# A graph-attention layer on one core: another order of the first two tiles, and the high half of W taken on VectorE

**Profile.** How to read it: one execution, slowest core, us unless ns; L and a number is a source line. 1 busy time by engine, 2 the same in 40 slices (tenths; PEclk the granted TensorE clock), 3 DMA queues, 4 the chain that set the end, 5 groups by cost and what they waited for, 6 DMA issues and landing times.

```text
span 474.0 us, 9235 instructions
## 1 busy us (share of the span) xinstructions
PE 450.3 (95%) x3970; PEld 395.8 (84%) x3970; DVE 373.5 (79%) x443; ACT 406.6 (86%) x340; POOL 1.0 (0%) x7
## 2 busy tenths in 40 slices
PE   6978893999999999999999999999999999999996
PEld 5636782988989898989898989989898989898984
DVE  6966868797888888787878797988888787878232
ACT  3947989899999999999999999999999999999200
POOL 0000000000000000000000000000000000000000
PEclk9887997999999999999999999999999999999999
DMA  8444209899696979888889888795969889868400
GB/s 299 168 173 184 91 1 177 178 161 218 133 214 136 192 184 162 195 168 168 180 187 177 180 169 210 128 240 121 200 169 173 187 149 204 167 98 170 90 12 11
DMA packets 197175, 76.12 MB, mean 161 GB/s; under 512 B 188160, under 2 KB 194304, under 8 KB 194576
## 3 DMA queue, kind: packets, MB, share of 16 engines
q1 hardware_dynamic: 197136, 75.55, 74.2%
HBM read 26.21 MB, written 2.13 MB: 60 GB/s over the span
## 4 chain that ended last, share of the span: by engine, by line
PE 87%; ACT 7%; DVE 4%; issue 1%; DMA 1%; SPq 0%; ACTq 0%
PE u_ps L302 23%; PE u_ps L301 23%; PE u_ps L300 22%; PE f_ps L314 9%; PE tp L282 7%; ACT e L436 2%; PE tp L255 1%; PE tp L324 1%; ACT e L420 1%; ACT wt L395 1%; ACT wt L444 1%; ACT rows L452 1%; DVE stats L536 1%; DMA wt<-in_x_dram 1%; DVE wt L619 1%
## 5 line engine op out<-in xcount | busy, mean ns | idle before, releaser
L300 PE MATMUL u_ps<-wt,h_hi 128*128 128x256 f16 x1024 | 279.3, 273 | 1.4 <-DVE wt L619 1.4
L302 PE MATMUL u_ps<-wt,h_lo 128*128 128x256 f16 x1024 | 279.3, 273 | 0.0
L301 PE MATMUL u_ps<-wt,h_hi 128*128 128x256 f16 x1024 | 279.3, 273 | 0.0
L613 DVE CUSTOM_DVE_ANT_0 e<-e,adj_sb 128x2048 f32<-128x2048 f32 x64 | 146.1, 2284 | 15.1 <-ACT e L420 15.1
L629 DVE SCALAR_TENSOR_TENSOR rows<-e,rows 128x2048 f16<-128x2048 f32 x45 | 103.1, 2292 | 41.2 <-ACT rows L452 41.2
L436 ACT ACTIVATE e<-e,neg_max 128x2048 f32<-128x2048 f32 x64 | 127.5, 1992 | 1.2 <-DVE neg_max L613 1.2
L420 ACT ACTIVATE e<-dst_rows,src_col 128x2048 f32<-128x2048 f32 x63 | 125.6, 1993 | 1.2 <-DMA dst_rows<-dst_dram 1.2
L300 PEld LDWEIGHTS u_ps<-wt,h_hi 128*128 128x128 f16 x1024 | 100.3, 98 | 13.2 <-issue 1.6
L301 PEld LDWEIGHTS u_ps<-wt,h_hi 128*128 128x128 f16 x1024 | 100.3, 98 | 11.7
L302 PEld LDWEIGHTS u_ps<-wt,h_lo 128*128 128x128 f16 x1024 | 100.2, 98 | 11.7
L452 ACT ACTIVATE rows<-e 128x2048 f16<-128x2048 f32 x45 | 86.0, 1912 | 1.4
(11 more groups left out here) (60 smaller groups left out, 113.1 us busy)
## 6 DMA issues: line engine op xcount, KB each, us to landing
adj_sb<-in_adj_dram SPq DMA_DIRECT2D x16, 1024.0 KB, 5.6
dst_rows<-dst_dram SPq DMA_DIRECT2D x3, 1024.0 KB, 6.3
x_out<-in_x_dram SPq DMA_DIRECT2D x16, 128.0 KB, 2.8
out_dram<-x_out SPq DMA_DIRECT2D x16, 128.0 KB, 2.0
wt<-in_x_dram SPq DMA_DIRECT2D x3, 512.0 KB, 6.5
wt<-rows SPq DMA_TRANSPOSE x90, 4.5
rows<-in_L_gnn_W_dram SPq DMA_DIRECT2D x2, 512.0 KB, 9.7
wt<-in_L_gnn_a_dram SPq DMA_DIRECT2D x1, 1024.0 KB, 10.3
```

Of the source, the lines that this page charges most:

```text
L300: pe.matmul(u_ps[:, p, f, :], h_parts[0], w_parts[0], start=(c == 0), stop=False)
L301: pe.matmul(u_ps[:, p, f, :], h_parts[0], w_parts[1], start=False, stop=False)
L302: last = pe.matmul(u_ps[:, p, f, :], h_parts[1], w_parts[0], start=False, stop=(c == TILES - 1))
L613: nc.vector.tensor_tensor_reduce(e[:, h, :], e[:, h, :], adj_sb[:, t % 2, :], -1.0, FLT_MAX, ALU.add, ALU.min, neg_max[:, h:h + 1]).then_i ...
```

**Old kernel.**

| | us |
|---|---|
| median of 3 runs | 476.81 (476.19 to 476.84) |
| profiled execution | 476.02 |
| its span in the trace | 474.0 |
| TensorE busy | 450.3 (95%) |
| ScalarE busy | 406.6 (86%) |
| VectorE busy | 373.5 (79%) |
| mean granted TensorE clock | 0.978 of full |

**Computes.**

```python
# x [2048, 256], adj [2048, 2048], W [256, 4*256], a [4, 512, 1], all float32
h  = relu(layernorm(x))
ht = (h @ W).reshape(N, 4, 256).transpose(1, 0, 2)
src = einsum('hnd,hd->hn', ht, a[:, :256, 0])
dst = einsum('hnd,hd->hn', ht, a[:, 256:, 0])
e   = leaky_relu(src[:, :, None] + dst[:, None, :], 0.01) + adj[None]
out = x + (softmax(e) @ ht).mean(axis=0)
```

**Modification.** Six things are done, all in the first two tiles; the rest of the diff only rewrites counts and branches that come out as before (`turns(t, h)` is t for heads 0 to 2, so head 1 of tile 1 is turned by DMA before and after).

- 44 idle matmuls run ahead of the wait for `src_ready`, in place of 32 behind it; 12 in place of 16 stand behind head 1.
- ScalarE: `leaky(0, 2)` ahead of `exp(0, 1)`.
- VectorE: `scores(0, 2)` and both first `lo_head` ahead of `find_w_max`, and `find_w_scale` behind `lo_head(0, 2)`; the matmul that spreads the maximum stands behind the sums of the first pair's first half.
- The high half of W: from ScalarE at the end of tile 0 to VectorE behind `scores(1, 2)`.
- VectorE in tile 1: `lo_rows(1, 0)` ahead of, and `lo_w` behind, `scores(1, 2)` and `lo_rows(1, 1)`.
- `final_products(0, 0)` from tile 0, ahead of the last sums, to tile 1, behind head 3's transposes; its `output(0, 0)` to tile 2.

```diff
+            stay_busy(44, idle_ps)
             pe.wait_ge(src_ready, 2)
-            stay_busy(32, idle_ps)
             transpose_head(0, 0)
             pe.wait_ge(dst_copied, 2)
             stay_busy(8, u_ps[:, 1, 0, :])
             transpose_head(0, 1)
-            stay_busy(16, u_ps[:, 1, 0, :])
-            pe.wait_ge(w_max_ready, 1)
-            pe.matmul(f_ps[:, 0, 0:P], w_max[:, :].to_broadcast([P, P]), ident[:, :], start=True,
-                      stop=True).then_inc(w_max_spread, 1)
+            stay_busy(12, u_ps[:, 1, 0, :])
             pe.wait_ge(h_split, BATCHES)
             weighted_sum(0, 0, 0, first)
             transpose_head(0, 2)
             weighted_sum(0, 0, 0, second)
+            pe.wait_ge(w_max_ready, 1)
+            pe.matmul(f_ps[:, 0, 0:P], w_max[:, :].to_broadcast([P, P]), ident[:, :], start=True,
+                      stop=True).then_inc(w_max_spread, 1)
             transpose_head(0, 3)
             weighted_sum(0, 0, 1, every)
             weighted_sum(0, 1, 0, every)
-            final_products(0, 0)
             weighted_sum(0, 1, 1, every)
             for t in range(1, TILES):
                 weighted_sum(t, 0, 0, every)
                 transpose_head(t, HEADS - 1)
+                if t == 1:
+                    final_products(0, 0)
                 final_products(t - 1, 1)
...
             leaky(0, 1)
             exp(0, 0)
+            leaky(0, 2)
             exp(0, 1)
-            leaky(0, 2)
             hi_head(0, 0)
             hi_head(0, 1)
...
             hi_head(0, 3)
-            hi_w()
...
+            def hi_w():
+                dve.wait_ge(scale_step, 4)
+                nc.vector.tensor_scalar(w16[:, 0], w_sb, w_scale[:, 0:1], None, ALU.mult).then_inc(w_hi_ready, 1)
...
             scores(0, 1)
+            scores(0, 2)
+            lo_head(0, 0)
+            lo_head(0, 1)
+            scores(0, 3)
             find_w_max()
-            lo_head(0, 0)
-            scores(0, 2)
-            lo_head(0, 1)
-            find_w_scale()
-            scores(0, 3)
             scores(1, 0)
             lo_head(0, 2)
+            find_w_scale()
             lo_head(0, 3)
             for t in range(1, TILES):
                 scores(t, 1)
+                lo_rows(t, 0)
+                if t > 1:
+                    lo_head(t - 1, HEADS - 1)
+                    if t == 2:
+                        output(0, 0)
+                    output(t - 2, 1)
+                scores(t, 2)
+                if t == 1:
+                    hi_w()
+                lo_rows(t, 1)
                 if t == 1:
                     lo_w()
                     invert_sums(0)
-                lo_rows(t, 0)
-                if t > 1:
-                    lo_head(t - 1, HEADS - 1)
-                    output(t - 2, 1)
-                scores(t, 2)
-                lo_rows(t, 1)
                 lo_u(t - 1, 0)
                 scores(t, 3)
...
-                output(t - 1, 0)
+                if t > 1:
+                    output(t - 1, 0)
```

More of the change, by code:

```diff
@@ L49, in group, with turns @@
         return 2 * (sum(len(pe_heads(s)) for s in range(t)) + list(pe_heads(t)).index(h))
+    def turns(t, h):
+        return sum(h not in pe_heads(s) for s in range(t + 1))
     ctx = ExitStack()
@@ L189, in turn @@
                 for part, halves in enumerate((hi_of_rows, lo_of_rows)):
-                    sp.wait_ge(halves[h], t)
+                    sp.wait_ge(halves[h], turns(t, h))
                     sp.dma_start_transpose(wt[:, t % 2, part, h], rows16[:, h, part]).then_inc(turned[h], 16)
@@ L220, in _ @@
                     load_x(t)
-                for h in range(2, TURNED):
-                    turn(t, h)
+                turn(t, 2)
                 if t + 2 < TILES:
@@ L294, in weighted_sum @@
                         else:
-                            pe.wait_ge(turned[h], TURN_INC * t)
+                            pe.wait_ge(turned[h], TURN_INC * turns(t, h))
                     wait(pe, u_split, sums_before(t - 1, p) + 1)
@@ L370, in _ @@
             weighted_sum(0, 1, 0, every)
-            final_products(0, 0)
             weighted_sum(0, 1, 1, every)
             for t in range(1, TILES):
-                for h in range(TURNED, HEADS - 1):
-                    transpose_head(t, h)
                 weighted_sum(t, 0, 0, every)
                 transpose_head(t, HEADS - 1)
+                if t == 1:
+                    final_products(0, 0)
                 final_products(t - 1, 1)
@@ L418, in leaky @@
                     else:
-                        act.wait_ge(lo_of_rows[h], t - 1)
+                        act.wait_ge(lo_of_rows[h], turns(t - 1, h))
                 nc.scalar.activation(e[:, h, :], dst_rows[:, h, :], ACT.Prelu,
@@ L448, in hi_rows @@
                 act.wait_ge(exp_done, HEADS * t + h + 1)
-                wait(act, turned[h], TURN_INC * (t - 1))
+                wait(act, turned[h], TURN_INC * turns(t - 1, h))
                 if t == 1 and h == 2:
@@ L459, in hi_u @@
                     u_hi_done, 1)
-            def hi_w():
-                act.wait_ge(scale_step, 4)
-                nc.scalar.activation(w16[:, 0], w_sb, ACT.Copy, scale=w_scale[:, 0:1]).then_inc(w_hi_ready, 1)
             root(0)
@@ L507, in _ @@
                 exp(t, 2)
-                if TURNED == 3:
-                    hi_rows(t, 2)
+                hi_rows(t, 2)
                 if t + 1 < TILES:
                     leaky(t + 1, 0)
-                if TURNED == 2:
-                    hi_head(t, 2)
                 exp(t, 3)
@@ L627, in lo_rows @@
             def lo_rows(t, h):
-                dve.wait_ge(hi_of_rows[h], t)
+                dve.wait_ge(hi_of_rows[h], turns(t, h))
                 nc.vector.scalar_tensor_tensor(rows16[:, h, 1], e[:, h, :], W_SCALE, rows16[:, h, 0], ALU.mult,
@@ L700, in _ @@
                     invert_sums(0)
-                lo_rows(t, 0)
-                if t > 1:
-                    lo_head(t - 1, HEADS - 1)
-                    output(t - 2, 1)
-                scores(t, 2)
-                lo_rows(t, 1)
                 lo_u(t - 1, 0)
                 scores(t, 3)
-                if TURNED == 3:
-                    lo_rows(t, 2)
-                output(t - 1, 0)
+                lo_rows(t, 2)
+                if t > 1:
+                    output(t - 1, 0)
                 if t + 1 < TILES:
                     scores(t + 1, 0)
-                if TURNED == 2:
-                    lo_head(t, 2)
                 lo_u(t - 1, 1)
```

**After the run.** Change in run time: -0.95%.

| | before | after |
|---|---|---|
| median, runs taken in turn (us) | 476.50 (475.85 to 476.84) | 472.03 (471.52 to 473.15) |
| ratio, with its 95% interval | | 0.9905 (0.9884 to 0.9927) |
| profiled execution, its span | 476.02, 474.0 | 471.52, 469.6 |
| TensorE busy | 450.3 | 451.7 |
| mean granted TensorE clock | 0.978 | 0.985 |

A forecast was written before the change was run, and what follows sets the result against it. TensorE was taken to bound the kernel from about 80 us on. The first sum of tile 1 comes 8.4 us earlier, less 1.3 and 1.7 gives 5.4, cut to 4.6: 472.2 us predicted, range 470.2 to 474.8.

The forecast's parts named there:

- its figure for a turn: Tile 1, DMA turn of head 1's low rows: 3 to 4.5 us from the rows' end to the first sum.
- The main cause: Tile 0, TensorE's 7.2 us stall ahead of the first final products: the remaining sums of tile 0 would run in it.
- Tile 0 gets on about 2 us earlier: Tile 0: head 1's split ends at about 49, not 51.89, and ScalarE's last split about 2 us earlier.
- ScalarE begins tile 1 about 4 us earlier, 2 of them from W: Start of tile 1 on ScalarE: about 4 us earlier, with 1.99 us of W gone from ScalarE.
- The rows of head 1 in tile 1 come first: Tile 1, VectorE: head 1's low rows end near 75.3, not 78.85, with W's high half costing at most about 2.3 us.
- The first sum of tile 1 near 79.5: Start of tile 1's sums on TensorE: near 79.5, where before near 87.9, so 8.4 us earlier.
- What is given back: TensorE in tile 1: 1.31 us for the moved final products and about 1.7 for the low clock behind the new gap.
- The last step, 0.8 us off for ScalarE's slack: Whole kernel: ScalarE has about 1 us of slack a tile and moves by 4 alone, so 5.4 became 4.6.
- the old start put 0.2 late: First sum of tile 1 in the kernel before: taken to start near 87.9 us.

**Why the prediction was right.**

It was right in the way, in the size, and in what the gain is made of. The start of tile 1 was forecast too early and a limit was taken off that did not bind; these two nearly cancelled. One of the reasons that it gave for the earlier start of tile 0, and its figure for a turn, were misread from the trace.

**The main cause.** TensorE stood still for 7.2 us ahead of the first final products, while the last sum of tile 0, 5.2 us of work that was ready, stood behind them. The changed kernel does that sum in the gap, and brings forward the rows that set the start of tile 1; that start moved from 87.74 to 80.58 us of the span. It takes both. With the products moved alone, the kernel took 475.89 us (ratio to before 0.9972, interval 0.9957 to 0.9987), since tile 1 waited 5.7 us for a turn of rows that had come no earlier. With all but that move, it took 476.01 (0.9980, 0.9965 to 0.9995), since the products then waited 7.9 us. With both it took 472.03 (0.9905, 0.9884 to 0.9927).

**Tile 0 gets on about 2 us earlier: right in size, one reason wrong.** The prediction gave two reasons: the maximum of W leaves the way of head 0's low half, and the idle matmuls start earlier. The maximum was in nobody's way there. VectorE was done with it at 41.41 us in the kernel before, and stood idle for 3.64 us until ScalarE had the high half ready:

```profile
45.06 2.36 DVE L619 SCALAR_TENSOR_TENSOR wt<-tp,wt 128x1024 f16<-128x1024 f32 x2 [3.64 <-ACT wt L444]
```

ScalarE waited for head 0's transposes, and these for 32 idle matmuls that began only at 37.06. With the idle matmuls ahead of the wait the transposes start at 38.88 for 42.93, and that low half at 43.03 for 45.06. The trace thus puts the gain on the idle matmuls and on the order that follows them; they were not tried alone.

**ScalarE begins tile 1 about 4 us earlier, 2 of them from W: near.** It began 3.4 us earlier (64.79 to 61.35). Of what is missing, 0.5 us went to a cost that the prediction did not have: the changed kernel's TensorE waited 2.7 us in head 1's transposes of tile 0, its granted clock fell to 0.50, and the next eight transposes took 1.55 us for 1.08. With the stall ahead of tile 1 filled by idle matmuls, the same start of tile 0 had a wait of 1.7 us there and a clock of 1.00, and ScalarE took 26.8 us from its leaky scores of head 1 to tile 1, for 27.2 in the changed kernel and 30.8 before: the full 4 us.

**The rows of head 1 in tile 1 come first: right.** Their low half was forecast to end near 75.3 instead of 78.85; it ended at 75.41. The high half of W took VectorE 1.28 us where at most 2.3 were allowed, and that made up for ScalarE's 3.4 instead of 4. That W lies on ScalarE's side of the chain was shown: with this half of W back on ScalarE alone, the turn landed 2.0 us later and the kernel took 474.53 us for 472.03 (ratios 0.9957 and 0.9905). The Trainium skill, "VectorE: DVE Perf Modes", section "The perf-mode tier table (the rule you actually need)", gives for 2048 elements of float32 in SBUF 1227 ns to `tensor_scalar` and 2293 to `tensor_tensor`. The trace agrees: the high half, a `tensor_scalar`, took 1.28 us, and the low half, another operation but with two tensors as well, 2.35.

**The first sum of tile 1 near 79.5: this step was off, by 1.1 us.** The turn of the low rows landed at 80.49, 5.1 us behind its source, where 3 to 4.5 were forecast. The forecast took its figure from a row that ends at 88.31, 3.2 us behind the last source of the six turns before. But that row is the sync engine's: it ends when the last turn has been issued, and not when it has landed. Of the six, the last alone is (start, us)

```profile
85.18 3.13 SPq L191 DMA_TRANSPOSE wt<-rows  x1
```

The turn of head 1's low rows took 4.39 us in the changed kernel from the start of its issuing to its landing (the median of all 90 turns is 4.5), so by an estimate from these the sum could start no earlier than 79.9 behind rows that end at 75.41. The other 0.7 us is a collision: the sync engine was issuing the turn of the high rows, from 73.11 to 76.05, when the low rows were ready at 75.41, and began on theirs at 76.10. That issuing had taken only 1.74 us for the same rows in the kernel before; why it took 2.94 here is not shown.

**What is given back: right.** 1.31 us for the moved products was forecast and is what the chain shows (2.62 for 24 matmuls). For the low clock behind the new stall 1.7 was forecast; the sum behind it took 6.66 us for 5.24, so 1.4. With the stall filled by idle matmuls it took 5.23. The final products took 2.72 us behind the stall in the kernel before and 1.31 later, so one of the two levels of the clock is twice the other. The Trainium skill, "TensorE: Matmul & The Clock Gate", section "What's actually happening", names two states, 1.2 and 2.4 GHz, and the trace agrees.

**The last step, 0.8 us off for ScalarE's slack: wrong here.** The prediction cut its net of 5.4 to 4.6, since ScalarE would come forward by less than TensorE. In the changed kernel TensorE waited for nobody from the start of tile 1 to the end of the last sum. The measured sum is 7.16 (87.74 to 80.58), less 1.31, less 1.42: 4.43 us, which is the whole gain. The term was not without ground, but the engine and the size were others. In the changed kernel VectorE's split sum ended at 101.49, 0.6 us before the first products of tile 1 needed it at 102.09. With the clock's 1.4 us won back as well, TensorE met that limit, waited 0.7 us, and kept 0.5 of the 1.4.

So the late start (1.1 too little) and the limit that did not bind (0.8 too much taken off), with 0.3 less for the clock and the old start put 0.2 late, set a gain of 4.6 beside a measured 4.5. What was understood is the order of the waits; that the total came this near is luck.

**Still open.** How much of the start's gain (idle matmuls earlier, the maximum of W later) shows in the time: with the old start alone put back the kernel took 472.98 us against 472.03, with intervals that overlap; the traces put it at 1.2 us. Its parts were not tried apart, and neither was VectorE's new order in tile 1 by itself.

**What to carry to other kernels.**

When the engine that sets the time waits inside its own queue, ask what stands behind the wait and is ready: moving the waiting piece back is worth the ready work only if what comes after that work is ready too, so price the next wait before counting the first one. Here each half of the change was worth 0.2 to 0.3% and both together 0.95%. A stall also costs the low clock behind it (1.4 to 2.0 us here for stalls of 3.9 to 7.9 us), and filling it pays only up to the next engine's limit.

**What the runs showed of the hardware.**

- Issuing a turn by DMA held the sync engine for 1.3 to 3.5 us in the changed kernel, and the next one was not begun before that, though its rows were ready: 0.7 us late in the changed kernel (rows ready at 75.41, begun at 76.10) and 0.7 with the high half of W back on ScalarE (77.42, 78.13). The spread over all 90 turns, from the view of their source line (duration in ns: min/median/max), and the time from the start of issuing to landing:

```profile
L195 SPq DMA_TRANSPOSE wt<-rows x90: 1317/2018/3525, 67.3 to 435.5; - x90
...
DMA to landing us min/median/max: 4.2/4.5/6.3
```

- What the low clock costs behind a stall did not follow the stall's length. The time from TensorE's first matmul behind it to the start of head 3's transposes of tile 1 in the timeline, less the same work at the full clock (5.24 us a sum, 1.31 for 12 products), was 1.7 us behind a stall of 3.9 us, 1.4 behind 4.5, 1.6 behind 5.7, 2.0 behind 6.3, 1.6 behind 7.2 (the kernel before) and 2.0 behind 7.9. Behind the shortest, of 3.9 us (the old start of tile 0), the first matmuls of the sum still ran at the full clock, and it fell while they were running: 0.88 was granted between 80 and 84 us, and 0.69 between 84 and 88, where the changed kernel was at 1.00 again.
- The same order of tile 0 met the low clock in some executions and not in others. Ahead of head 1's transposes of tile 0 TensorE waited 2.7 us in the changed kernel and 3.2 with the products back in tile 0, and 0.50 was granted between 46 and 48 us in both; it waited 1.7 us with the high half of W back on ScalarE and with the stall filled, and 1.00 was granted.
